# Eleven one-hot lookups in place of nine in a DLRM tower: fewer gathers, 16-bit indices, a smaller descriptor ring

**Profile.** How to read it: one execution, slowest core, us unless ns; L and a number is a source line. 1 busy time by engine, 2 the same in 40 slices (tenths; PEclk the granted TensorE clock), 3 DMA queues, 4 the chain that set the end, 5 groups by cost and what they waited for, 6 DMA issues and landing times.

```text
span 387.1 us, 14370 instructions
## 1 busy us (share of the span) xinstructions
PE 316.2 (82%) x6097; PEld 297.3 (77%) x6097; DVE 250.4 (65%) x451; ACT 148.4 (38%) x249; POOL 268.7 (69%) x283
## 2 busy tenths in 40 slices
PE   0666749959999689968999699969999699975795
PEld 0656638948899679967899689958999589964684
DVE  3799687945299716974299717974499518940153
ACT  2345514433425243533435243434335233542201
POOL 6777777777777777777777777777777777772020
PEclk9999959997999899998999899998999899996997
DMA  7956753652363426351263416352443326321310
GB/s 219 242 156 201 214 197 97 194 180 58 103 188 79 153 58 207 83 176 47 93 193 80 152 48 217 78 169 54 165 128 99 126 54 208 84 54 25 137 39 1
DMA packets 28670, 48.92 MB, mean 126 GB/s; under 512 B 17508, under 2 KB 19202, under 8 KB 27745
## 3 DMA queue, kind: packets, MB, share of 16 engines
q1 hardware_dynamic: 19809, 30.55, 25.3%
q0 software_dynamic: 8832, 17.94, 16.8%
HBM read 37.97 MB, written 10.49 MB: 125 GB/s over the span
## 4 chain that ended last, share of the span: by engine, by line
POOL 55%; issue 21%; PE 17%; DMA 5%; DVE 1%; ACT 1%; POOLq 0%; DVEq 0%; ACTq 0%
POOL rows L310 55%; PE ps_m L387 6%; PE ps_o L356 4%; PE ps_g L376 4%; DMA rows<-in_tbl,ids_now 2%; PE ps_t L341 2%; DMA rows<-in_tbl,ids_sb 2%; PE ps_o L426 1%; DMA ids_sb<-in_ids_rows 1%; PE ps_t L426 0%; ACT gram L544 0%; DVE h L639 0%; DVE h L641 0%; ACT shared L559 0%; DVE h_lo L627 0%
## 5 line engine op out<-in xcount | busy, mean ns | idle before, releaser
L310 POOL DMA_INDIRECT rows<-in_tbl,ids_now x238 | 228.7, 961 | 72.6 <-issue 71.7
L652 DVE TENSOR_TENSOR onehot<-ids_oh,rowid 128x512 fp32r<-128x512 int32 x288 | 180.6, 699 | 28.5 <-DMA ids_oh<-in_ids_flat 26.0
L356 PE MATMUL ps_o<-onehot,tab_hi 125*128 125x256 f32 x576 | 146.8, 293 | 20.2 <-DVE tab_lo L631 20.1
L356 PE MATMUL ps_o<-onehot,tab_lo 125*128 125x256 f32 x576 | 142.7, 285 | 0.0
L356 PEld LDWEIGHTS ps_o<-onehot,tab_hi 125*128 125x128 f32 x576 | 111.5, 193 | 22.3 <-issue 12.4
L356 PEld LDWEIGHTS ps_o<-onehot,tab_lo 125*128 125x128 f32 x576 | 111.6, 194 | 0.0
L529 ACT ACTIVATE ct<-ps_o 128x256 f32<-128x256 f32 x72 | 50.1, 696 | 83.8 <-PE ps_o L356 83.8
L341 PE MATMUL ps_t<-ident,rows 128*128 128x128 f32 x272 | 46.5, 290 | 36.9 <-DMA rows<-in_tbl,ids_now 28.6
L515 ACT ACTIVATE ct<-ps_t 128x512 f32<-128x512 f32 (+1 forms) x80 | 53.1, 668 | 49.6 <-PE ps_t L341 49.6
L376 PE MATMUL ps_g<-ct 128*32 128x27 f32 x4096 | 57.8, 203 | 8.0 <-issue 4.9
L341 PEld LDWEIGHTS ps_t<-ident,rows 128*128 128x128 f32 x272 | 33.0, 147 | 40.6 <-issue 18.3
(11 more groups left out here) (68 smaller groups left out, 264.3 us busy)
## 6 DMA issues: line engine op xcount, KB each, us to landing
ids_oh<-in_ids_flat SPq DMA_DIRECT2D x7, 1152.0 KB, 6.2
scratch<-gram SPq DMA_DIRECT2D x8, 864.0 KB
shared<-in_tbl SPq DMA_DIRECT2D x9, 448.0 KB
rows<-in_tbl,ids_now POOLq DMA_INDIRECT x238
scratch<-gram SPq DMA_DIRECT2D x8, 416.0 KB
shared<-scratch SPq DMA_DIRECT2D x85, 27.0 KB
d_in<-in_dense SPq DMA_DIRECT2D x8, 128.0 KB
shared<-in_w SPq DMA_DIRECT2D x4, 256.0 KB
```

The costliest lines, as they stand in the source:

```text
L310: pool.indirect_dma_start(rows[:, s, k, :], None, tables[n], bass.IndirectOffsetOnAxis(ap=ids[:, s, k:k + 1], axis=0)).then_inc(rows_lande ...
L356: mm = pe.matmul(ps_o[:, k % 2, 0:TILE], tab[0:KR, k, c, :], onehot[0:KR, unit % RING, at, :], start=(c == 0 and part == 0), stop=(c == KC ...
L652: dve.tensor_tensor(onehot[:, unit % RING, :, :], ids_oh[:, k, :].unsqueeze(1).broadcast_to(shape), rowid[:, c:c + UNIT].unsqueeze(2).broa ...
```

**Timings so far.**

| | before |
|---|---|
| median of 3 runs | 391.7 us (390.95 to 393.84) |
| span of the profiled execution | 387.1 us |
| TensorE busy | 316.2 us, 82% |
| TensorE weight loads | 297.3 us, 77% |
| VectorE busy | 250.4 us, 65% |
| ScalarE busy | 148.4 us, 38% |
| GpSimd busy | 268.7 us, 69% |
| chain that ended last | GpSimd 55%, issue 21%, TensorE 17%, DMA 5% |

**Reference program.**

```python
# ids: (2048, 26); each table: (rows, 128)
e = jnp.stack([tbl_0[ids[:, 0]], ..., tbl_25[ids[:, 25]]], axis=1)
combined = jnp.concatenate([dense[:, None, :], e], axis=1)            # (2048, 27, 128)
interactions = jnp.einsum('bfd,bgd->bfg', combined, combined)
z = jnp.concatenate([dense, interactions[:, iu, ju]], axis=1)         # 351 pairs
h = jnp.concatenate([z, dense], axis=1)                               # (2048, 607)
h = jnp.maximum(h @ W_top1 + b_top1, 0.0)                             # 512
h = jnp.maximum(h @ W_top2 + b_top2, 0.0)                             # 256
y = h @ W_top3
```

**Patch.** Tables 19 and 24 move from the gathered ones to the looked-up ones: eleven are looked up (44 one-hot units a tile, a ring of 11), 15 are gathered (30 gathers a tile). The indices of the lookups are 16-bit numbers in place of 32-bit ones, which makes the broadcast of them to 128 partitions and its buffer smaller. The scratch for DMA descriptors is set to 4096 bytes a partition (the default is 16384), which frees SBUF. The gathered tables make four transpose groups in place of five, and the special places of the fifth fall away.

```diff
-ONEHOT = [1, 4, 6, 7, 10, 11, 12, 13, 15]
+ONEHOT = [1, 4, 6, 7, 10, 11, 12, 13, 15, 19, 24]
-RING = 9
+RING = 11
-LAST_GROUP = len(GROUPS) - 1
-assert PARTS == N1 == LAST_GROUP == 4
+assert PARTS == N1 == len(GROUPS) == 4
+DMA_SCRATCH = 4096
...
-        ids_oh = sb("ids_oh", [P, NO, TILE], I32)
+        ids_oh = sb("ids_oh", [P, NO, TILE], U16)
...
                 for half in range(2):
                     transposes(t, 1, 2 * half, first)
                     transposes(t, 1, 2 * half + 1, first)
-                    dot_products(t, 0, [2 * half], first)
-                    if half == 1 and not with_layer1:
-                        transposes(t, 1, LAST_GROUP, first)
-                    dot_products(t, 0, [2 * half + 1], first)
-                    if half == 1 and with_layer1:
-                        transposes(t, 1, LAST_GROUP, first)
+                    dot_products(t, 0, [2 * half, 2 * half + 1], first)
                     if with_layer1:
                         layer1(t - 1, half, first_mlp)
...
                     save_transposes(t, 1, 2 * half)
                     save_transposes(t, 1, 2 * half + 1)
-                    if half == 1 and not with_layer1:
-                        save_transposes(t, 1, LAST_GROUP)
                     save_gram(t, 0, half, first)
-                    if half == 1 and with_layer1:
-                        save_transposes(t, 1, LAST_GROUP)
...
-    nc = bacc.Bacc("TRN2", target_bir_lowering=False, num_devices=1)
+    nc = bacc.Bacc("TRN2", target_bir_lowering=False, num_devices=1, dynamic_dma_scratch_size=DMA_SCRATCH)
...
-        "ids_flat": ids[:, ONEHOT].reshape(TILES, TILE, NO).transpose(0, 2, 1).reshape(TILES, NO * TILE),
+        "ids_flat": np.ascontiguousarray(ids[:, ONEHOT]).view(np.uint16)[:, ::2].reshape(TILES, TILE, NO).transpose(0, 2, 1).reshape(TILES, NO * TILE),
```

More of the change, by code:

```diff
@@ L27 @@
 I32 = mybir.dt.int32
+U16 = mybir.dt.uint16
 ALU = mybir.AluOpType
@@ L561, in save_h1, with save_first_gram @@
                                    bias=b1_sb[:, n:n + 1]).then_inc(h1_saved, 1)
-            def save_first_gram(t, first, with_layer1):
+            def save_first_gram(t, first):
                 for half in range(2):
@@ L585, in _ @@
             take_ids(1, 0)
-            save_first_gram(0, True, False)
+            save_first_gram(0, True)
             take_ids(1, 1)
@@ L600, in tile @@
                     take_ids(t + 1, 0)
-                save_first_gram(t, False, not last)
+                save_first_gram(t, False)
                 if not last:
```

**Forecast.** GpSimd paced the steady tiles before, TensorE would after. From 391.7 us, 13 us of tile gain off and 1 us of head loss on gave about 379.5 us; range 372 to 390 us.

**After the run.** The edit saved 2.9% of the run time.

The changed kernel takes 380.2 us (median of 4 runs, 379.35 to 380.97) against 391.4 us (four runs of the kernel before); the ratio is 0.971, 95% interval 0.968 to 0.974. Where executions of one kernel lay more than 1.5% above its quickest, the ratios leave them out. The profiled execution has a span of 378.2 us and took 380.1 us. In these kernels a run's time is 1.8 to 2.2 us above its span. Spans of the kernel before in later runs were 387.8 to 392.2 us, so its profiled execution (387.1 us) was a quick one, and the two profiles lie 8.9 us apart where the medians lie 11.2 us apart.

The account below looks back on a forecast made before the run.

Parts of the forecast that it names:

- GpSimd sets the pace before, 42.5 to 43 us a tile, and needs 37.5 us afterwards: Steady tiles: 34 gathers take GpSimd 42.5 to 43 us; four fewer save 5.0 us, leaving about 37.5 us.
- TensorE gains 4.0 us of lookups, loses 0.4 us of transposes, and sets the pace: Steady tiles: 32 more lookup matmuls (4.0 us), four fewer transposes (0.4 us) bring TensorE from 39 to 42.6 us.
- The clock stays at its upper level once the wait for rows is gone, so a tile takes 40.4 to 41 us: TensorE in steady tiles: without the wait for rows, 1.7 to 2 us less, so 40.4 to 41 us against 42.5.
- Over seven tile periods a gain of 10 to 15 us: Whole loop: the shorter tile period, 40.4 to 41 us against 42.5, gains 10 to 15 us over seven periods.
- The head loses 1 to 2 us: Head: two more tables, at least 5.6 us of one-hots, mostly hidden by rows arriving 5 us earlier; 1 to 2 us lost.
- The indices give nothing: Index broadcast: 16-bit indices shorten a transfer off the path, so no gain is counted.
- a ring stall would make it 409 us: Rival: quarter-sized descriptor ring makes GpSimd wait; 1.5 us a gather, 45 us a tile; slower by over 1% given 0.09.

**Why the prediction was right in its time, and where a step missed.**

The main cause of the measured 11 us is that four gathers fewer a tile take GpSimd off the critical path. With those gathers gone and no lookup added in their place the kernel took 355.4 us, and its tiles 37.8 us and not 42.9 us; with the lookups added and all gathers kept it took 392.8 us, no gain; with the 16-bit indices and the small ring alone the ratio was 1.001 in two of four executions (392.4 and 392.9 us), the other two being longer. Beside 30 gathers the added lookups make TensorE the slowest, and part of the gain goes back: 380.2 us, 40.9 us a middle tile, TensorE busy 99% of it.

- *GpSimd sets the pace before, 42.5 to 43 us a tile, and needs 37.5 us afterwards.* Right: 42.9 us measured, and 37.8 us where nothing else stood in the way.
- *TensorE gains 4.0 us of lookups, loses 0.4 us of transposes, and sets the pace.* Borne out: with 30 gathers its busy time in a middle tile is 36.8 us without the two lookups and 40.5 us with them, 3.7 us and not 4.0, and the chain of the changed kernel is 80% TensorE. The 0.4 us of the transposes was not measured by itself.
- *The clock stays at its upper level once the wait for rows is gone, so a tile takes 40.4 to 41 us.* Right: granted clock 1.00 in the middle tiles and 40.9 us a tile. Before, the mean was 0.96: the lower of the two levels (1.2 and 2.4 GHz) held for part of each tile, after TensorE had waited 3.0 to 3.5 us for rows. The Trainium skill ("TensorE: Matmul & The Clock Gate", section "Wait — 56ns, not 53.3ns?") has back-to-back matmuls start N / 2.4 GHz plus about 2.5 ns apart at the upper level and N / 1.2 GHz at the lower; for 256 columns that makes an estimate of 109 and 213 ns. The traces agree on the lower (0.21 us) and show 0.12 us at the upper, where the measurement decides.
- *Over seven tile periods a gain of 10 to 15 us.* This is the step that missed. Only tiles four to seven gained their 2.0 to 2.2 us, 8.2 us together; the second gained 0.7 us (nothing in a second profile of the changed kernel), the third lost 1.5 us, the last with the tail gained 0.7 us. The forecast took every tile for a middle tile. In the tiles whose TensorE instructions run for the first time, pauses appear with no wait for data: 16.1 us of them against 4.7 us before.
- *The head loses 1 to 2 us.* It lost nothing: the first tile's transposes ended at 58.1 us, in a second profile at 58.7 us, against 58.8 us before. With the gathers gone and no table added they ended at 53.2 us, so the gathers gone gave 5.6 us there and the two tables took back 4.9 us of it.
- *The indices give nothing; a ring stall would make it 409 us.* The indices gave nothing, and no steady stall showed: the median gather is 944 ns with either ring. But in one execution with the small changes alone two gathers took 6.50 us each, and two of four took 398.6 and 403.1 us; whether the small ring does this now and then is open.
- The two misses partly offset each other, and the profiled execution of before was some 2 us quicker than the median (medians fell by 11.2 us, the profiled spans by 8.9 us). That 379.5 us met 380.2 us so closely owes something to this.

How the missing gain fits: in the kernel before, TensorE waited for rows in those tiles too. The likeliest reading is that its instructions came in meanwhile, and that the pauses came to light when the wait for data went. A run without the added lookups points the same way: with the gathers gone alone, the second tile had 3.8 us of such pauses (0.7 us in the kernel before) and took 38.9 us, no less than the 38.6 us before.

The Trainium skill ("Runtime: NRT & Kernel Launch", section "Instruction fetch mechanics") describes an engine's instruction memory as refilled in 16 KiB blocks of 256 instructions, and a taken branch to a target outside the current two-page window as a stall while that page is fetched. The trace agrees on the block: an instruction packet is 16384 bytes, and in the changed kernel 11 come from 90 to 150 us, in the third tile and its neighbours. It does not agree on the window for TensorE: a pass of the loop is 792 matmuls and as many weight loads, far more than two blocks, and yet none of its four returns to the head (at 149.0, 189.6, 230.2 and 270.8 us) brought a packet: none came between 148.0 and 317.8 us.

With eight matmuls fewer in each of the two added lookups, two of the four returns cost 3.6 us each, and 18 packets came from 150 to 318 us; that kernel took 385.3 us although it did less work. The length of a pass does not decide by itself: passes of about 764 matmuls (the kernel before) and of 792 came back without packets, and this one has 776. No run took the fetches away by itself, so the cause of the pauses is argued and not shown.

It also stays open whether TensorE in the middle tiles is held by its work alone: a run that was to take 1.5 us of work a tile away, with the instructions kept, took away only 0.2 us by the starts of its matmuls (378.6 us, 40.4 us a middle tile, against 380.3 and 41.0 us beside it). The fetching of instructions is not what holds the middle tiles, as no packet comes in them.

**What to carry to other kernels.**

Find the runner-up before you relieve the engine that sets the pace: its busy time, less what it loses at the low clock behind its waits, plus the work moved to it, gives the new period, here 40.4 to 41 us against 40.9 us measured. Then count how many tiles are really of that kind: the first pass of a loop and the parts that run once had 11 us more of pauses once the waits for data were gone. A two by two of "less here" and "more there" shows in two runs what a change of both is made of.

**What was not expected.**

- Fewer instructions can cost time: sixteen matmuls a tile fewer, 385.3 us against 380.2 us (three of four executions took 385 us or more, one 379.7 us), with two pauses of 3.6 us at the loop's head and instruction packets up from 25 to 42.
- A 32-column matmul of 32 rows of output saves next to nothing between large ones: the pair took 0.23 us, two large ones 0.24 us.
- A one-hot of 128x512 takes 699 ns with 16-bit and with 32-bit indices alike.
